# Gated cross attention with an expert layer: two batches projected transposed, logits by 32-row tiles into two banks

### What is the reference?

```python
# x (16, 128, 256), ctx (16, 128, 128), pos (16, 128, 2), 32 heads of 8
def attention(x, ctx, pos, Wq, Wkv, Wout, bout):
    q = (x @ Wq).reshape(b, n, 32, 8)
    k, v = jnp.split(ctx @ Wkv, 2, axis=-1)          # the same shape
    q, k = apply_axial_rope(q, pos), apply_axial_rope(k, pos)
    # pairs (x1, x2) -> (x1 cos - x2 sin, x1 sin + x2 cos), 4 angles per token
    w = softmax(einsum('bqhd,bkhd->bhqk', q, k) / sqrt(8))
    return einsum('bhqk,bkhd->bqhd', w, v).reshape(b, n, 256) @ Wout + bout

x = x + tanh(g_xattn) * attention(layernorm(x), ctx, pos, ...)
x = x + tanh(g_ffn) * experts(layernorm(x), ...)   # 8 experts of 256 -> 256 -> 256, router, low rank on two
```

### What was edited?

- Queries and keys of two batches are projected at once with the weights as the stationary operand, so that they come out transposed (features on partitions, 256 tokens as columns). The columns of Wq and Wkv are put in another order when they are split.
- The rotation works on that layout: tables of cosine and sine for all tokens are made at the start by matmuls with the identity, and the partner of each feature comes by a shuffle of partitions within groups of 32 on VectorE. GpSimd multiplies by the sine and adds (for the first queries VectorE does).
- High and low fp16 parts are spread by DMA into the operands QT and KT, six transfers for each two batches. No fp16 operand is transposed any more; only the maxima are (128x16), twice per batch, and a DMA puts them into QT.
- Logits and transposed logits are 32 matmuls each per batch with 31 or 32 rows, in four blocks of eight, each block in two banks and two row groups. A block waits for the maximum, or both exponentials, of the one before. The maxima are four reductions of 1024, the exponentials still eight of 512, and each half of a value product waits for one of them.
- The value product of the last block moves to the next step, the second layer norm is transposed two batches at a time, and the 16-bit high parts are made by ScalarE.

```diff
-            def spread_k(b, par):
-                sp.wait_ge(kT_sb, b + 1)
...
-                for j in range(QUAD):
-                    r = slice(j * ROWS, (j + 1) * ROWS)
-                    sp.dma_start(KP[r, par, j, :, :].rearrange("p g n -> p (g n)"), KT[r, :]).then_inc(kp_dma, 16)
+            def spread(m, S, hi, lo, T, kinds, done):
+                if m >= 2:
+                    sp.wait_ge(p2_ps, BLOCKS * (2 * m - 2))
+                for n, kind in enumerate(kinds):
+                    sp.wait_ge(lo if kind else hi, m + 1)
+                    sp.dma_start(T[n:P:4, m % 2].rearrange("p u n -> p (u n)"),
+                                 S[:, kind].rearrange("p c n -> p (c n)")).then_inc(done, 16)
+            def spread_max(b, half):
+                sp.wait_ge(mT_sb, 2 * b + half + 1)
+                sp.dma_start(QT[ROWS * (2 * half + 1) - 1:ROWS * (2 * half + 2):ROWS, (b // 2) % 2, :, toks(b)],
+                             MT[:, half, :]).then_inc(m_dma[half], 16)
...
+        def rotate(eng, ops, m, W, Rt, terms, turn, rot):
+            eng.wait_ge(terms, 2 * (m + 1))
+            ops.tensor_tensor(W, W, SIN[:, PT * m:PT * (m + 1)].unsqueeze(1).to_broadcast([P, 2, PT]),
+                              ALU.mult).then_inc(turn, 1)
+            eng.wait_ge(turn, m + 1)
+            ops.tensor_tensor(Rt, Rt, W, ALU.add).then_inc(rot, 1)
...
+            def m_evac(b, half):
+                act.wait_ge(mT_ps, 2 * b + half + 1)
...
+                nc.scalar.activation(MT[:, half, :], TB16[0:2 * UNITS, 0:P], ACT.Copy).then_inc(mT_sb, 1)
+            def exps(b, k):
+                n = BLOCKS * b + k
+                act.wait_ge(p2_ps, n + 1)
+                if n >= 2:
+                    act.wait_ge(av_ps, n - 1)
+                for j in range(2):
+                    nc.scalar.activation(E[:, k % 2, 512 * j:512 * (j + 1)], LT[:, j, :], ACT.Exp,
+                                         scale=SCALE).then_inc(exp_done, 1)
...
+            def rope(m, bank, ready, Rt, W, lo, terms):
...
+                nc.vector.tensor_tensor(Rt, bank.rearrange("p (c n) -> p c n", c=2),
+                                        COS[:, PT * m:PT * (m + 1)].unsqueeze(1).to_broadcast([P, 2, PT]),
                                         ALU.mult).then_inc(terms, 1)
+                nc.vector.stream_shuffle(W.rearrange("p c n -> p (c n)"), bank, SWAP).then_inc(terms, 1)
+            def row_max(b, k):
+                dve.wait_ge(p1_ps, BLOCKS * b + k + 1)
+                half, part = divmod(k, 2)
+                nc.vector.tensor_reduce(MX[:, b % 2, half, :, 4 * part:4 * (part + 1)],
+                                        LM.rearrange("p j (u n) -> p j u n", u=4), AX_X, ALU.max).then_inc(max_done, 1)
...
+            def tables(m):
...
+                for a in range(2):
+                    for b in range(2):
+                        for h in range(SLOTS):
+                            last = mm(TABLE_BANK[m % 2][ROWS * h:ROWS * (h + 1), PT * a + P * b:PT * a + P * (b + 1)],
+                                      TRIG[:, a, 2 * m + b, :], ID[:], start=True, stop=True)
+                last.then_inc(tab_ps, 1)
...
+            def heads(b, k):
+                m = (b // 2) % 2
+                for u in range(4 * (k % 2), 4 * (k % 2) + 4):
+                    for j in range(2):
+                        h = ROWS * (2 * (k // 2) + j)
+                        yield j, slice(P * (u % 4), P * (u % 4 + 1)), h, (m, u, toks(b))
+            def logits(b, k):
...
+                if BLOCKS * b + k:
+                    pe.wait_ge(max_done, BLOCKS * b + k)
+                for j, cols, h, at in heads(b, k):
+                    rows = slice(h, h + ROWS - 1)
+                    last = mm(LM[:, j, cols], QT[(rows, *at)], KT[(rows, *at)], start=True, stop=True)
+                last.then_inc(p1_ps, 1)
+            def logits_t(b, k):
+                if k % 2 == 0:
+                    pe.wait_ge(m_dma[k // 2], 16 * (b + 1))
...
+                if BLOCKS * b + k:
+                    pe.wait_ge(exp_done, 2 * (BLOCKS * b + k))
+                for j, cols, h, at in heads(b, k):
+                    rows = slice(h, h + ROWS)
+                    last = mm(LT[:, j, cols], KT[(rows, *at)], QT[(rows, *at)], start=True, stop=True)
+                last.then_inc(p2_ps, 1)
...
+            def step(i):                      # the parts of TensorE's step, b = i, f = i + 1, t = i - 1
+                logits_t(b, 0); logits(f, 0); transpose_m(b, 1); attend(t, 3); project_q(m)      # m: odd steps
+                logits_t(b, 1); logits(f, 1); attend(b, 0); transpose_o(t); project_v(f)
+                logits_t(b, 2); logits(f, 2); transpose_m(f, 0); attend(b, 1); transpose_a(t); transpose_h(h)
+                logits_t(b, 3); logits(f, 3); project_k(m); attend(b, 2); project_o(t); transpose_h2(w)
```

More of the change, by code:

```diff
@@ L47, in flamingo_kernel @@
     HEADS, HD = 32, 8
[L48 to L53, removed]
+    SLOTS = 4
+    UNITS = HEADS // SLOTS
+    ROWS = P // SLOTS
+    BLOCKS = 4
+    PAIRS = B // 2
+    PT = 2 * P
     NE, WCOLS = Wexp.shape[0], Wexp.shape[2]
@@ L227, in flamingo_kernel @@
+        m_dma = [sem(f"m_dma{i}") for i in range(2)]
         p2_ps, exp_done, av_ps = sem("p2_ps"), sem("exp_done"), sem("av_ps")
@@ L244, in flamingo_kernel, with q_pair, k_pair, h_pair @@
         block = ctx.enter_context(nc.Block())
-        def pipeline(eng, step):
-            for i in range(-2, B):
-                step(i, i % 2)
         def live(b):
-            return not isinstance(b, int) or 0 <= b < B
+            return 0 <= b < B
+        def q_pair(i):
+            return (i + 3) // 2 if i % 2 and i + 3 < B else None
+        def k_pair(i):
+            return (i + 2) // 2 if i % 2 == 0 and i + 2 < B else None
+        def h_pair(i):
+            return (i + 4) // 2 if i % 2 == 0 and i + 4 < B else None
+        def n_pair(i):
+            return (i + 5) // 2 if i % 2 and i + 5 < B else None
+        def h2_pair(i):
+            return (i - 3) // 2 if i % 2 and i >= 3 else None
+        def toks(b):
+            return slice(P * (b % 2), P * (b % 2 + 1))
         @block.sync
@@ L297, in load_low_rank @@
                     sp.dma_start(LORA_B[:, n], c.rearrange("l r f -> r l f")).then_inc(d_lora, 16)
[L299 to L302, removed]
-                    load_low_rank()
-            pipeline(sp, step)
+            def step(i):
+                if live(i):
+                    spread_max(i, 1)
+                if k_pair(i) is not None:
+                    spread_k(k_pair(i))
+                if live(i + 1):
+                    spread_max(i + 1, 0)
+                if q_pair(i) is not None:
+                    spread_q(q_pair(i))
+                if i == B - 3:
+                    load_low_rank()
+            spread_q(0)
+            spread_k(0)
+            for e in range(2):
+                sp.dma_start(WS[:, e, :], Wexp[EXPERT[e]]).then_inc(d_ws[e], 16)
+            for i in range(-1, B):
+                step(i)
             sp.wait_ge(lora_ps, 3 * NL)
@@ L510, in router @@
                 did(nc.gpsimd.tensor_tensor(gt, gt, eq, ALU.add))
+                if between is not None:
+                    norm2(between[1])
                 pool.wait_ge(r_dve, rd + 1)
@@ L529, in router @@
                 assert cnt[0] == rp + 21
-            pipeline(pool, step)
-            router(0, B - TG, 0, 0, 0, between=B - 1)
+            for i in range(-1, B):
+                step(i)
+            router(0, B - TG, 0, 0, 0, between=(B - 2, B - 1))
             low_third(1, 2)
@@ new lines, in ordered, with k_weights, q_weights @@
+            def ordered(w, n):
+                return w.rearrange("p (c a b d i) -> p c a b d i", c=2, a=2, b=2, d=HD)[:, n]
+            def k_weights():
+                act.wait_ge(d_pw[1], 16)
+                for n in range(2):
+                    nc.scalar.activation(ordered(PWH[:, 1, 0:D], n), columns(PW[:, 1, 0:D], n),
+                                         ACT.Copy).then_inc(wk_hi, 1)
+            def q_weights():
+                act.wait_ge(d_pw[0], 16)
+                for k in range(DK):
+                    for n in range(2):
+                        nc.scalar.activation(ordered(PWH[:, 0, D * k:D * (k + 1)], n),
+                                             columns(PW[:, 0, D * k:D * (k + 1)], n), ACT.Copy).then_inc(wq_hi, 1)
@@ new lines, in c_high, with norm1 @@
+            def c_high(m):
+                act.wait_ge(d_ctx[0 if PT * m < CTX0 else 1], 16)
+                if m >= 2:
+                    act.wait_ge(v_ps, 2 * m - 2)
+                    act.wait_ge(c_lo, m - 1)
+                nc.scalar.activation(CH[:, m % 2, :], CTX[:, PT * m:PT * (m + 1)], ACT.Copy).then_inc(c_hi, 1)
+            def norm1(m):
+                act.wait_ge(shift1_done, 1 if 2 * m < PARTS[1].start else 2)
+                if m:
+                    act.wait_ge(hT_ps, m)
+                for b in (2 * m, 2 * m + 1):
```

(259 more changed lines are left out.)

862 lines of the change are left out of this document (340 added, 522 removed).

### What did one profiled run look like?

How to read it: one execution, slowest core, us unless ns; L and a number is a source line. 1 busy time by engine, 2 the same in 40 slices (tenths; PEclk the granted TensorE clock), 3 DMA queues, 4 the chain that set the end, 5 groups by cost and what they waited for, 6 DMA issues and landing times.

```text
span 499.0 us, 11220 instructions
## 1 busy us (share of the span) xinstructions
PE 467.2 (94%) x4048; PEld 383.0 (77%) x4048; DVE 317.8 (64%) x745; ACT 252.4 (51%) x466; POOL 210.0 (42%) x284
## 2 busy tenths in 40 slices
PE   1599999989999999999999999999999999999997
PEld 1366777767777776676788888888888888888886
DVE  4598888888888887634375645454545454545454
ACT  5668888878888888635152322222222222222221
POOL 5566665556666555248264406015042072180000
PEclk9679999999999999999999999999999999999999
DMA  9600001101000003000120100101002000000022
GB/s 277 208 23 24 24 23 28 29 24 32 24 24 23 23 24 85 3 1 5 59 66 0 64 0 6 60 0 64 0 1 63 0 0 0 0 1 1 0 69 101
DMA packets 13741, 18.20 MB, mean 36 GB/s; under 512 B 4608, under 2 KB 10368, under 8 KB 13696
## 3 DMA queue, kind: packets, MB, share of 16 engines
q1 hardware_dynamic: 11488, 17.51, 11.3%
q10 hardware_dynamic: 2208, 0.08, 0.3%
HBM read 11.30 MB, written 2.10 MB: 27 GB/s over the span
## 4 chain that ended last, share of the span: by engine, by line
PE 84%; ACT 4%; DMA 4%; DVE 2%; issue 2%; SPq 2%; POOL 1%; DVEq 0%; ACTq 0%; POOLq 0%
PE PS L1127 59%; PE PS L1218 7%; PE PS L1183 5%; PE PS L1204 5%; PE PS L1161 4%; DMA KP<-KT 3%; ACT E L617 2%; SPq L289 2%; PE PS L1116 1%; PE PS L1229 1%; ACT KT L596 1%; DMA CTX<-in_ctxT 1%; PE PS L1137 1%; PE PS L1235 1%; PE PS L1254 1%
## 5 line engine op out<-in xcount | busy, mean ns | idle before, releaser
L1033 DVE TENSOR_TENSOR SM<-SM,PS 128x512 f32<-128x512 f32 x64 | 43.8, 687 | 105.7 <-PE PS L1127 62.9
L719 ACT ACTIVATE SM<-PS 128x512 f32<-128x512 f32 x64 | 38.2, 598 | 139.4 <-PE PS L1127 139.4
L1127 PE MATMUL PS<-H2H,WH 128*128 128x512 f32 x256 | 100.4, 392 | 0.8 <-DVE SM L1033 0.8
L1127 PE MATMUL PS<-H2H,WL 128*128 128x512 f32 x256 | 100.3, 392 | 0.0
L1127 PE MATMUL PS<-H2L,WH 128*128 128x512 f32 x256 | 100.2, 391 | 0.0
L858 DVE TENSOR_REDUCE QS<-PS 128x4 f16<-128x512 f32 x128 | 87.1, 694 | 10.2 <-PE PS L1183 8.7
L617 ACT ACTIVATE E<-PS 128x512 f32<-128x512 f32 x128 | 72.8, 599 | 5.8 <-PE PS L1204 5.8
L1127 PE MATMUL PS<-WH,MH 128*128 128x256 f32 x256 | 71.7, 280 | 0.7 <-issue 0.7
L1127 PE MATMUL PS<-WH,ML 128*128 128x256 f32 x256 | 71.6, 280 | 0.0
L1127 PE MATMUL PS<-WL,MH 128*128 128x256 f32 x256 | 71.6, 280 | 0.0
L726 ACT ACTIVATE MH<-SM 128x512 fp32r<-128x512 f32 x64 | 40.2, 629 | 35.4 <-DVE SM L1033 35.3
(11 more groups left out here) (168 smaller groups left out, 819.0 us busy)
## 6 DMA issues: line engine op xcount, KB each, us to landing
WS<-in_Wexp SPq DMA_DIRECT2D x8, 768.0 KB, 4.3
KP<-KT SPq DMA_DIRECT2D x64, 64.0 KB, 2.0
X<-in_x SPq DMA_DIRECT2D x4, 512.0 KB, 8.1
out<-X SPq DMA_DIRECT2D x8, 256.0 KB, 2.2
CTX<-in_ctxT SPq DMA_DIRECT2D x1, 896.0 KB, 6.6
PW<-in_Wkv SPq DMA_DIRECT2D x1, 256.0 KB, 4.9
PW<-in_Wq SPq DMA_DIRECT2D x1, 256.0 KB, 5.1
PW<-in_Wout SPq DMA_DIRECT2D x1, 256.0 KB, 4.9
```

The lines of the kernel that those rows point to most:

```text
L719: nc.scalar.activation(SIL[:, c, :], PS[:, c, :], ACT.Silu).then_inc(silu_done, 1)
L1033: nc.vector.tensor_tensor(MID[:, c, :], SIL[:, c, :], PS[:, 2 + c, :], ALU.mult).then_inc(m_done, 1)
L1127: last = mm(dst, s, m, start=n == 0, stop=n == len(ops) - 1)
```

### How fast was the old version?

| | |
|---|---|
| median of 3 runs | 499.18 us (499.13 to 499.84) |
| profiled execution, its own time | 500.8 us |
| its span | 499.0 us |
| mean granted TensorE clock | 0.986 of full |
| PE, DVE, ACT, POOL busy, share of the span | 94%, 64%, 51%, 42% |
| chain that ended last, by engine | PE 84%, ACT 4%, DMA 4%, DVE 2% |

### What happened to the run time?

Change in run time: +1.6%.

| | before | after |
|---|---|---|
| median | 499.23 us (499.13 to 499.84, 4 runs) | 507.0 us (504.7 to 510.7, 4 runs) |
| ratio | | 1.016, 95% interval 1.0096 to 1.0224 |
| profiled execution, own time and span | 500.8 and 499.0 us | 506.15 and 504.4 us |
| mean granted clock | 0.986 | 0.958 |

What follows compares the result with a forecast made beforehand. No single attention engine was taken as full; TensorE, VectorE and ScalarE wait for each other in turn. 499 - 26 for a pitch near 10.0 us instead of 11.6, + 5 for the start, gave 478 us, between 463 and 494.

Steps and rivals of the forecast that it cites:

- 26 for shorter steps: Attention steps: pitch from 11.6 to near 10.0 us per batch, 16 times 1.6 = 26 us saved.
- 5 for a longer start: Start: 128 small table products, eight evacuations and more steps before the first transfer of keys add 5 us.
- the expert stage is unchanged: Expert stage, after attention: no change in time, so no term in the sum.
- the products and evacuations of the cosine and sine tables: Start: 128 small table products and eight evacuations, part of the 5 us added.
- more steps before the first transfer of keys: Start: a longer way to the first transfer of keys, part of the 5 us added.
- The double maximum: VectorE, attention steps: eight maxima of 0.695 us become four of twice the width, estimated at 1.23 us.
- the 2.2 less that were forecast: VectorE, per batch: wider maxima, rotation of two batches together and copies moved to ScalarE save some 2.2 us.
- some 2: ScalarE, per batch: key and query evacuations go, smaller copies come, some 2 us less; exponentials stay at 8 times 0.60.
- 9.3 us of VectorE plus 0.7 of waits: Attention pitch: about 9.3 us VectorE work, plus 0.7 us because blocks wait for whole maxima or exponentials; near 10.0 us.
- near 7 us: GpSimd, per batch: it gains the second multiply and its load stays near 7 us.
- The strongest way to the other side: Transposed logits: maxima transfers (2 us or more) end last twice per batch, 1 us each; pitch 12, time 510; slower 0.11.

### Why was the prediction wrong?

**The direction, and the main cause: the handover to the experts.** The forecast was 499 us, less 26 for shorter steps, plus 5 for a longer start, 478 in all; it said that the expert stage is unchanged and gave the end of attention no term. The instructions of the experts are indeed the same, and from the first down product on they take 261.5 us against 262.4. But between the first product with the experts' weights and the first down product the time went from 20.3 to 31.5 us. The change normalizes the last two batches later and puts the layer norm of batch 15 on GpSimd behind four router operations of 1.8 to 2.2 us each, where before the last layer norm stood ahead of these four. TensorE waits 7.72 us for it, and the wait costs it the clock, which is at half from 226.7 to 240.4 us. With nothing changed but the place of this one layer norm, right behind that of batch 14, the stretch took 20.4 us and the kernel 494.55 us: 12.5 us less than 507.0 and about 1% faster than the kernel before. This is what made the change slower rather than faster. The two kernels show the new place, the shortened diff doesn't; the step that failed was to cost only the repeated part of the pipeline and to take its last turn as free.

That is not the whole miss. Without it the kernel would still be some 17 us over the forecast. The trace of the changed kernel ends at 504.4 us (499.0 before), 26.4 over 478: 11.2 us are the handover, 6.4 the start, 9.7 the steps, less 0.9 in the rest of the expert stage.

**The start.** A term of 5 us was given; it is 11.4 (first transposed logits at 41.5 us instead of 30.1). The reasons given were the products and evacuations of the cosine and sine tables, and more steps before the first transfer of keys. The first is wrong: with tables for one pair of batches only, the mark came at 42.4 us and the time was 506.72, though that run also lost some 1.3 us to half clock. The second is there: of the 11.4 us, 8.3 lie ahead of the first logits, which start at 31.7 us instead of 23.4 and wait for that transfer. The other 3.1 lie behind them, where six products of the keys' projection at half clock (1.59 us) stand ahead of the mark and the first maximum is held until 34.0 by VectorE's statistics of twelve batches (2.7 us for eight of them, then 2.4 us of waiting for GpSimd, which raises the twelve variances to a power for it). How much each of these costs was not tried.

**The steps.** The work taken away was sized rightly: the double maximum took 1.215 us for 1.23, the durations of VectorE's operations add up to 9.3 us per batch instead of 11.5, the 2.2 less that were forecast, ScalarE's busy time fell by 1.8 us per batch for "some 2" and TensorE's by 1.9 (9.1 against 11.0). VectorE's busy time, in which spans that overlap count once, fell by 1.2 only (8.7 against 10.0). What was sized too small is the waiting. The pitch was to be 9.3 us of VectorE plus 0.7 of waits, 10.0 in all, and was 10.7, so the waits are twice that; the steps gave 16.3 us where 26 were forecast. GpSimd was counted by its load, "near 7 us" (6.6 measured), and its place in the order at nothing, and this is most of the gap in pitch: with the rotation ahead of the layer norm of the batch two back a batch took 10.1 us on average in place of 10.7 (batches 4 to 12; two undisturbed steps 20.3 in place of 20.9), and the time was 499.27 us. Leaving out GpSimd's multiplication by the sine with the old order gave 506.39 us, no gain in time: GpSimd stood idle for the variance instead (30.2 us of waiting in 80, from 15.5). Apart from the pitch, the first two steps ran at half clock (0.50 from 39.0 to 59.5 us) and took 12.1 and 12.4 us, 3.6 us more together than two undisturbed ones; the kernel before had its half clock in the start, from 17.3 to 31.0 us.

**The strongest way to the other side** was said to be the transfer of the maxima, if it ended last twice per batch with 1 us each. It took about 2 us, as supposed (2.12 us once in the chain of waits), but between 88 and 173 us it ended a wait of TensorE's products once, for 0.7 us, and in the whole kernel six times, for 4.1 us together. The time did end on the other side, by another cause.

**What stays open.** With both orders mended the kernel took 489.53 us, at 10.1 us per batch in undisturbed steps: close to the pitch of the forecast, 10.0. What sets this pace isn't VectorE's load: with the maxima over half of the keys VectorE had some 4 us less per two steps and these took about 0.9 us less. TensorE is busy for 35.2 of 40 us at this pace, and another order of its own work was not tried. The wait of each block for both banks was not taken away by itself.

### What carries over to other kernels?

Cost the first and the last turn of a pipeline by their own rows: when a stage is moved one step later, look at what its last instance now stands behind in its engine's queue. An operation that waits for another engine should not stand ahead of work that is ready and that others wait for; there, making the work shorter gained nothing in time (506.39 us against 507.0) and changing its place gained 7.7 us. A term for the start needs the chain of the start, not the sum of its new instructions.

### What did the runs show of the hardware?

Products of 31 or 32 rows in two row groups start in pairs, full ones one by one. After and before, in the chain of waits (L1264 are the transposed logits with 32 rows, L1240 the logits with 31):

```profile
138.01 0.33 PE PS L1264 x8
138.34 0.23 PE PS L1240 x8
```

```profile
106.67 0.45 PE PS L1204 x8
```

Eight products of 31 rows and 128 columns, in alternating row groups and banks, took 0.23 us of the chain where eight of 128 rows took 0.45. Their starts in the trace come two by two, 4 ns apart, with 55 ns from pair to pair; the full ones start every 56 ns, and a single product takes 0.21 us there and 0.22 here. The 0.33 us of the transposed logits has the same four pairs and 0.1 us up to the next block. The Trainium skill says in "TensorE: Matmul & The Clock Gate", in the section "Why this matters for your kernels", that a product with few rows is not shorter by itself and the gain is that tiles in distinct row groups run at once. The trace agrees.

The sum of two 128x512 float32 operands took 0.69 us on VectorE and 1.27 us on GpSimd (line 356 of the changed kernel, on both engines), a factor of 1.84. The Trainium skill, "GPSIMD Engine Reference", section "Performance versus the Vector engine", has 1.96 for the same operation at four times the length; the trace is near it.

The granted clock fell to 0.50 inside the steps too, without a long wait. In the changed kernel it was 0.50 from 148.2 to 151.6 us, after 10 us in which TensorE was busy for 9.1 and never waited more than 0.7 at once; in the one with half the maxima from 88.8 to 99.0 us, after 10 us with 7.8 busy and a longest wait of 1.7. The kernel before, busy for 37.7 of 40 us, had none in its steps after 31 us. In the 7.72 us of waiting at the handover, which began at 225.3 us, it fell at 226.7 and stayed at 0.50 to 240.4, 7.4 us after TensorE had work again.

The record of the granted clock can miss a stretch. In the kernel with one table it shows 1.00 from 40 to 60 us, but its products there have the durations of half clock:

```profile
49.45 0.61 PE L1261 MATMUL PS<-QK 32*128 32x128 f16 x8
...
61.79 0.40 PE L1261 MATMUL PS<-QK 32*128 32x128 f16 x8
```
